# Selection, diagonal and band masks: from matrix products on the scores to minima on the exponentials

### Which function is being tuned?

```python
# D = 2048, H = 16 heads of HD = 128, BS = 64, SEL = 8, WIN = 64; hidden width 8192
s_cmp = einsum(q, k_cmp) * scale                  # k_cmp, v_cmp: means over blocks of 64 tokens
p_cmp = softmax(where(cmp_mask, s_cmp, -1e30)); o_cmp = p_cmp @ v_cmp
sel = top_k(p_cmp + 2.0 * cur_blk, SEL)[1]        # 8 of 32 blocks for each query
slc_mask = blk_sel[..., idx // BS] & causal
s_full = einsum(q, k) * scale
o_slc = softmax(where(slc_mask, s_full, -1e30)) @ v
swa_mask = causal & (idx[:, None] - idx[None, :] <= WIN)
o_swa = softmax(where(swa_mask, s_full, -1e30)) @ v
o = (o_cmp * g_cmp + o_slc * g_slc + o_swa * g_swa) @ Wo
# around it: layer norm with a scale and shift from c @ wmod, residual,
# and a gated feed-forward: (gelu(h @ Wg0) * (h @ Wg1)) @ Wlinear
```

### What does the change do?

A head has 18 slots of scores without any masking product. The selection (now 0 or 2^127, by ScalarE's per-partition scale `tsc` on rows 32 to 63 of T) is stored to DRAM for each half of the queries and read back, each block's row repeated on 64 partitions, into one of eight mask buffers. VectorE takes the minimum of the exponentials and the mask, of the diagonal and `tri`, and of ten pieces of the slots and the band table, which go into a small buffer `PW` for the band's product with the values. Exponentials have eight buffers in place of four, and their products with the values come up to five slots later. Other work shifts with it: two of the last head's value tiles are computed in the last head itself, two of the output weights instead of four are loaded early, the modulation products run over 12 heads instead of 13, the loads of the residual input are spread, and the up-projection has four weight buffers instead of three.

```diff
+BAND = {5 * g + k: [(jl, a, 8 * a + jl) for jl, a in b]
+        for g in range(2) for k, b in enumerate([[(0, 0)], [(0, 1)], [(1, 0), (3, 0)],
+                                                 [(1, 1), (3, 1)], [(2, 0), (2, 1)]])}
...
+PV_AT = {3: [("W", 0), ("W", 1)], 4: [("W", 2), ("W", 3)], 5: [("W", 4), ("D", 0), ("D", 1)],
+         6: [("D", 2), ("D", 3)], 7: [("D", 4)],
+         9: [("W", 5), ("W", 6)], 10: [("W", 7), ("W", 8), ("W", 9)],
+         11: [("D", 5), ("D", 6)], 12: [("D", 7), ("D", 8)], 13: [("D", 9), ("D", 10)],
+         14: [("D", 11), ("D", 12)], 15: [("D", 13)], 16: [("D", 14)], 17: [("D", 15)],
+         18: [("D", 16)], 19: [("D", 17)]}
...
+    MASK_AT.setdefault((2, 3, 4, 4, 5, 6, 7, 8)[_p] if _p < 8 else _p, []).append(_p)
+NP, NM = 8, 8
...
+LATE_V = [("V", H - 1, 1), ("V", H - 1, 3)]
+LATE_SLOTS = 5
...
-        at[16] = [("SC", n, 0)]
-        at[20] = [("T", n, 0)]
-        at[21] = [("T", n, 1)]
+        at[14] = [("SC", n, 0)]
+        at[17] = [("T", n, 0), ("T", n, 1)]
...
+        def store_sel(h, g):
+
+            e.wait_ge(f_evA, ACT_NO[("T", h, g)])
+            cols = slice(g * 512, (g + 1) * 512)
+            e.dma_start(out=sel_dr[h % 2, :, cols], in_=T_sb[32:64, h % 2, cols]
+                        ).then_inc(sel_st, 16)
+            e.wait_ge(sel_st, 16 * (2 * h + g + 1))
+
+        def load_mask(h, p):
+
+            g, segs = SLOTS[p]
+            gs = h * NSL + p
+            if gs >= NM:
+                e.wait_ge(pm_rdy, gs - NM + 1)
+            for (c, q0, wd, c0) in segs:
+                src = sel_dr[h % 2, 2 * c:2 * c + 2, g * 512 + q0:g * 512 + q0 + wd]
+                e.dma_start(out=M_sb[:, gs % NM, c0:c0 + wd],
+                            in_=src.unsqueeze(1).broadcast_to([2, 64, wd])
+                            ).then_inc(m_ld[gs % NM], 16)
...
-        for dc in range(4):
+        for dc in range(2):
             load_wo(dc)
         e.wait_ge(f_full, F_NO[("V", H - 1, 3)] + 1)
-        for dc in range(4, NDC):
+        for dc in range(2, NDC):
             load_wo(dc)
...
-            if kind == "D":
-                for (c, q0, wd, c0) in segs:
-                    qs = slice(g * 512 + q0, g * 512 + q0 + wd)
-                    diag = c < 8 and c >= 4 * g
-                    end = c0 + wd == 512
-                    mm = e.matmul(sb[:, c0:c0 + wd], eexp[:, c * 128:(c + 1) * 128],
-                                  T_sb[:, h % 2, qs], start=False, stop=end and not diag)
-                    if diag:
-                        mm = e.matmul(sb[:, c0:c0 + 128], ident, tri, start=False, stop=end)
...
-            e.wait_ge(wu_ld[hc % 3], 16 * (hc // 3 + 1))
+            e.wait_ge(wu_ld[hc % 4], 16 * (hc // 4 + 1))
...
+            if k == 0:
+                e.tensor_tensor(PW[:, 0, 0, :], heads(P, p), own, ALU.min).then_inc(pw_rdy, 1)
+                e.tensor_tensor(heads(P, p), heads(P, p), tri, ALU.min).then_inc(tri_k, 1)
...
+        def select(h, p):
+
+            gs = h * NSL + p
+            b = gs % NM
+            P = P_sb[gs % NP]
+            m_val[b] += 16 * len(SLOTS[p][1])
+            e.wait_ge(m_ld[b], m_val[b])
+            if p in TRI_SEQ:
+                e.wait_ge(tri_k, 6 * h + TRI_SEQ[p] + 1)
+            elif p in BAND:
+                e.wait_ge(pw_rdy, 10 * h + BSEQ[p] + 1)
+            else:
+                e.wait_ge(p_rdy, gs + 1)
+            e.tensor_tensor(P, P, M_sb[:, b, :], ALU.min).then_inc(pm_rdy, 1)
...
-                if p in WSEQ:
-                    e.wait_ge(p_rdy, gs + 1)
-                    which = 0 if p == 0 else 1
-                    e.tensor_tensor(P_sb[:, gs % 4, :], P_sb[:, gs % 4, :], swam[:, which, :],
-                                    ALU.mult).then_inc(pw_rdy, 1)
+                if p in BAND:
+                    band(h, p)
+                for q in MASK_AT.get(p, ()):
+                    select(h, q)
```

More of the change, by code:

```diff
@@ L21 @@
 CUR = 4194304.0
-KEYOFF = -32768.0
+KEEP = 2.0 ** 127
 EPS = 1e-5
@@ L176, in _small_at @@
     if n < H:
-        at[16] = [("SC", n, 0)]
-        at[20] = [("T", n, 0)]
-        at[21] = [("T", n, 1)]
+        at[14] = [("SC", n, 0)]
+        at[17] = [("T", n, 0), ("T", n, 1)]
     return at
-MG_OF = [("MG", c // 5, 0 if c % 5 < 3 else 1) for c in range(64)]
+MG_OF = [("MG", c * 24 // 64 // 2, c * 24 // 64 % 2) for c in range(64)]
 MG_BLOCKS = {t: [c for c in range(64) if MG_OF[c] == t] for t in MG_OF}
@@ L190, in _pace @@
     tiles = _long_tiles(h)
-    costs = [COST[t[0]] for t in tiles for _ in range(N_MM[t[0]])]
+    slow = 2 if h == H - 2 else 1
+    costs = [COST[t[0]] * (slow if t[0] == "V" else 1) for t in tiles for _ in range(N_MM[t[0]])]
     ends = [int(x) for x in np.cumsum([N_MM[t[0]] for t in tiles])]
     total = sum(costs)
+    nsl = NSL if h < H - 1 else LATE_SLOTS
     counts, done_at, i, acc = [], {}, 0, 0.0
@@ L196, in _pace @@
         n0 = i
-        while i < len(costs) and (acc < total * (p + 1) / NSL - 1e-6 or p == NSL - 1):
+        while i < len(costs) and (acc < total * (p + 1) / nsl - 1e-6 or p >= nsl - 1):
             acc += costs[i]
@@ L263 @@
            for p in range(NSL)}
-WO_BANK = [6 + u % 2 if u < 8 else (6, 7, 4, 5)[u % 4] for u in range(32)]
+_ot = F_BANK[("OT", H - 1, 1)]
+WO_BANK = [6 + u % 2 if u < 8 else (9 - _ot, _ot, 6, 7)[u % 4] for u in range(32)]
 WO_PRIOR = [max([v for v in range(u) if WO_BANK[v] == WO_BANK[u]], default=None) for u in range(32)]
@@ L379, in build_nc @@
     swp = V_(B + 53376, [128, 2, 1024], BF16)
-    P_sb = V_(B + 57472, [128, 4, 512], BF16)
+    P_sb = [V_(B + 57472 + 1024 * i if i < 4 else DD + 4096 + 1024 * i, [128, 512], BF16)
+            for i in range(NP)]
     Tin = V_(B + 61568, [128, 8, 128], BF16)
@@ L423, in build_nc @@
     WM_OFF = [DD + 16384 + 4096 * i for i in range(4)] + [B + 45184, B + 28672, B + 49280, B + 53376]
+    WM_OFF += [C + 12288, C + 28672]
     wm_sb = [V_(o, [128, NDC, 128], BF16) for o in WM_OFF]
-    wo_sb = [V_(DD + 16384 + 4096 * dc if dc < 4 else A + 4096 * dc, [128, NDC, 128], BF16)
-             for dc in range(NDC)]
+    WO_OFF = [DD + 16384, DD + 20480, A, A + 4096] + [A + 4096 * dc for dc in range(4, NDC)]
+    wo_sb = [V_(o, [128, NDC, 128], BF16) for o in WO_OFF]
     x2 = V_(B, [128, NDC, OT], F32)
     h2 = V_(C, [128, 2, NDC, 512], BF16)
-    wu_sb = V_(DD, [128, 3, 2, NDC, 128], BF16)
-    t2 = V_(A + 12288, [128, 2, 512], BF16)
+    wu_sb = V_(DD, [128, 4, 2, NDC, 128], BF16)
+    t2 = V_(A + 8192, [128, 2, 512], BF16)
     x2b = V_(SC0, [128, 2, 512], BF16)
@@ L437, in build_nc @@
     gel = V_(SC0 + 10240, [128, 2, 512], BF16)
-    ones = V_(SC0 + 12288, [128, 128], BF16)
+    ones = V_(SC0 + 12544, [128, 128], BF16)
     act_lo = V_(A, [128, 32, OT], BF16)
     act_hi = V_(B, [128, 32, OT], BF16)
-    WL_OFF = [DD + 24576, DD + 8192, DD + 16384, DD] + [C + 8192 * i for i in range(4)]
+    WL_OFF = [DD + 8192 * i for i in range(4)] + [C + 8192 * i for i in range(4)]
     wl_sb = [V_(o, [128, 32, 128], BF16) for o in WL_OFF]
@@ L472, in load_xo, with swap, masks_ahead @@
             e.dma_start(out=x2[:, dc, :], in_=xoT[:, dc, :]).then_inc(xo_ld[dc], 16)
+        def swap(p):
+            h, i = p // 3, p % 3
+            second = ("Q", h, 1) if i == 0 else ("K", h, 2 * i - 1)
+            e.wait_ge(f_evA, ACT_NO[second])
+            if p >= 2:
+                e.wait_ge(rope_done, p - 1)
+            e.dma_start(out=swp[0:64, p % 2, :], in_=raw[64:128, p % 2, :]
+                        ).then_inc(sw_ld[p % 2], 16)
+            e.dma_start(out=swp[64:128, p % 2, :], in_=raw[0:64, p % 2, :]
+                        ).then_inc(sw_ld[p % 2], 16)
+        def store_sel(h, g):
[14 more added lines that the diff above has]
+                            ).then_inc(m_ld[gs % NM], 16)
+        def masks_ahead(h):
+            store_sel(h, 0)
+            for p in range(5):
+                load_mask(h, p)
+            store_sel(h, 1)
+            for p in range(5, NM):
+                load_mask(h, p)
+        for i in range(3):
+            swap(i)
+        masks_ahead(0)
         for h in range(H):
-            if h == H - 1:
+            if h == H - 2:
                 e.wait_ge(f_full, F_NO[("V", H - 2, 3)] + 1)
@@ L479, in sync_program @@
                     load_xo(dc)
[L480 to L489, removed]
+            swaps = _rope_pos(h)
+            for p in range(NM, NSL):
+                load_mask(h, p)
+                for i in swaps.get(p - NM + 3, ()):
+                    swap(3 * (h + 1) + i)
+            for q in range(NSL - NM + 3, NSL):
+                for i in swaps.get(q, ()):
+                    swap(3 * (h + 1) + i)
+            if h + 1 < H:
+                masks_ahead(h + 1)
         e.wait_ge(f_full, F_NO[("V", H - 1, 3)] + 1)
@@ L493, in sync_program @@
             load_xo(dc)
+        e.wait_ge(s_full, NSL * (H - 1))
+        load_xo(6)
+        e.wait_ge(s_full, NSL * H)
+        load_xo(7)
+        load_xo(8)
```

(78 more changed lines are left out.)

139 lines of the change are left out of this document (61 added, 78 removed).

### What did one profiled run look like?

The page is one execution under the profiler, slowest core; times in us unless marked ns, Lnnn a source line. Parts: engine busy times, 40 slices in busy tenths (PEclk is TensorE's granted clock), DMA queues, the critical chain, the costliest instruction groups (busy, mean ns, idle before and its releaser), DMA issues.

```text
span 2533.6 us, 43447 instructions; the slowest of 8 cores (2521.8 to 2533.6 us)
## 1 busy us (share of the span) xinstructions
PE 2383.1 (94%) x17616; PEld 1324.7 (52%) x17616; DVE 602.2 (24%) x1366; ACT 525.8 (21%) x888; POOL 138.1 (5%) x261
## 2 busy tenths in 40 slices
PE   2468999999999999899899999999999999999999
PEld 2345776667777766644344444444444444444444
DVE  4624333343433333326310000110000110000000
ACT  4402333333333333335200000000000000000000
POOL 1011010000001000100000000000000000000000
PEclk9969999999999999999999999999999999999999
DMA  9977555545444541662434444443443439555520
GB/s 232 239 132 125 89 87 90 102 81 109 85 89 90 108 76 39 126 195 75 83 69 82 73 78 82 85 83 70 80 79 72 84 67 174 117 108 118 116 67 34
DMA packets 60144, 252.57 MB, mean 100 GB/s; under 512 B 7728, under 2 KB 8240, under 8 KB 45616
## 3 DMA queue, kind: packets, MB, share of 16 engines
q0 software_dynamic: 37008, 184.76, 41.7%
q1 hardware_dynamic: 22944, 65.03, 7.8%
HBM read 405.15 MB, written 16.78 MB: 167 GB/s over the span
## 4 chain that ended last, share of the span: by engine, by line
PE 84%; DMA 9%; DVE 4%; issue 1%; ACT 1%; SPq 0%; DVEq 0%; ACTq 0%; POOL 0%; POOLq 0%
PE PS L905 34%; PE PS L921 17%; PE PS L607 10%; PE PS L621 7%; PE PS L700 4%; DMA ARENA<-ARENA 4%; DMA ARENA<-xtok 3%; PE PS L793 2%; PE PS L830 2%; PE PS L801 2%; DMA ARENA<-wmod 2%; PE PS L679 1%; PE PS L753 1%; DVE ARENA L1130 1%; PE PS L634 1%
## 5 line engine op out<-in xcount | busy, mean ns | idle before, releaser
L905 PE MATMUL PS<-ARENA 128*128 128x512 bf16 x4096 | 886.6, 380 | 7.7 <-ACT ARENA L1015 7.7
L905 PEld LDWEIGHTS PS<-ARENA 128*128 128x128 bf16 x4096 | 401.2, 98 | 493.0 <-issue 11.4
L921 PE MATMUL PS<-ARENA 128*128 128x512 bf16 x2048 | 442.2, 379 | 0.0
L607 PE MATMUL PS<-ARENA 128*128 128x512 bf16 x1440 | 345.2, 381 | 0.0
L921 PEld LDWEIGHTS PS<-ARENA 128*128 128x128 bf16 x2048 | 200.4, 98 | 241.6
L999 ACT ACTIVATE ARENA<-PS 128x512 bf16<-128x512 f32 x352 | 210.2, 598 | 471.1 <-PE PS L801 316.4
L1324 DVE TENSOR_TENSOR ARENA<-ARENA,PS 128x512 bf16<-128x512 bf16 x128 | 88.0, 688 | 780.3 <-ACT ARENA L1049 780.3
L621 PE MATMUL PS<-ARENA 128*128 128x128 bf16 x4096 | 256.0, 220 | 0.0
L1049 ACT ACTIVATE ARENA<-PS 128x512 bf16<-128x512 f32 x128 | 76.4, 598 | 788.9 <-PE PS L905 788.5
L621 PEld LDWEIGHTS PS<-ARENA 128*128 128x128 bf16 x4096 | 237.8, 98 | 2.5 <-issue 0.5
L607 PEld LDWEIGHTS PS<-ARENA 128*128 128x128 bf16 x1440 | 133.0, 98 | 129.4 <-issue 3.2
(11 more groups left out here) (106 smaller groups left out, 1264.2 us busy)
## 6 DMA issues: line engine op xcount, KB each, us to landing
ARENA<-wu POOLq DMA_DIRECT2D x64, 1024.0 KB, 7.8
ARENA<-wmod POOLq DMA_DIRECT2D x96, 512.0 KB, 12.8
ARENA<-wl POOLq DMA_DIRECT2D x32, 1024.0 KB, 9.0
ARENA<-wqkv POOLq DMA_DIRECT2D x48, 512.0 KB, 10.1
ARENA<-xtok SPq DMA_DIRECT2D x16, 1024.0 KB, 18.4
ARENA<-ARENA SPq DMA_DIRECT2D x96, 128.0 KB, 3.6
ARENA<-wo POOLq DMA_DIRECT2D x16, 512.0 KB, 21.0
ARENA<-xoT SPq DMA_DIRECT2D x16, 512.0 KB, 11.4
```

The costliest lines, as they stand in the source:

```text
L607: mm = e.matmul(bank(F_BANK[t]), wqkv_sb[:, n % 2, part, dc, :], hT[:, dc, i * 512:(i + 1) * 512], start=(dc == 0), stop=(dc == NDC - 1))
L905: mm = e.matmul(bank(2 * ((k + 2) % 4) + proj), wu_sb[:, hc % 3, proj, dc, :], h2[:, hf, dc, :], start=(dc == 0), stop=(dc == NDC - 1))
L921: mm = e.matmul(bank((2 * dc + hf + 4) % 8), wl_sb[u % 8][:, hl, :], act_at(part * 32 + hl)[:, hf * 512:(hf + 1) * 512], start=(part == 0 ...
```

### What were the times without the change?

| | before |
|---|---|
| median of 3 runs (lowest to highest) | 2534.44 us (2532.37 to 2534.79) |
| profiled execution: time; span of its slowest core | 2535.14 us; 2533.6 us |
| TensorE matmul busy | 2383.1 us, 94% |
| VectorE, ScalarE, GpSimd busy | 602.2, 525.8, 138.1 us |
| DMA queue of the weights (software) | 37008 packets, 184.76 MB, 41.7% of 16 engines' span |
| DMA queue of SyncE (hardware) | 22944 packets, 65.03 MB, 7.8% of 16 engines' span |

### What was expected?

TensorE was taken to bound the head loop: from 2534 us, 86 us less for work leaving TensorE, 8 us more for delays and a further 6 us less gave 2450 us, range 2434 to 2478.

### Did it help?

The kernel now needs 28.8% more time.

The change made the kernel slower: 3264.84 us (median; 3262.74 the lowest) against 2534.61 us, a ratio of 1.288 (95% interval 1.2855 to 1.2905), 730 us more. One execution of the changed kernel and some of the others fell into a state in which one die is slower; they are left out of all ratios and sums here.

A forecast was written before the change was run, and what follows sets the result against it.

The forecast's parts named there:

- The work that leaves TensorE: Head loop: selection products, band score products and diagonal products removed, 5.4 us a head, 86 us in 16 heads.
- VectorE's price: Head loop: 18 minima at 0.424 us, 16 small ones at 0.2 us, four multiplications fewer; about 9 us more on some 22.
- the sentence that priced the mask traffic: Head loop: masks add some 2.3 MB a head, roughly 46 GB/s beside 96; a 128 KB copy lands in 3.6 us.
- The 8 us allowed for late masks: Whole kernel: 8 us in all for late masks, rotations delayed behind mask loads, and output weights that arrive later.
- A store, a load and the evacuation fit into about 8 us: Each head: store, load and evacuation fit into the slots between T and the first minimum, about 8 us.
- The way to the other side: Head loop: mask loads saturate DMA engines or hold the queue; some 58 us a head, 2580 us in all; slower 0.06.
- The last head, where 7 us of idle time were to be filled: Last head: its 7 us of idle time between 1010 and 1060 us is partly filled by two moved value tiles.
- The fourth weight buffer: Up-projection: a fourth weight buffer may give 1 or 2 us.

### Why was the prediction wrong?

The prediction was 2450 us, in a range of 2434 to 2478; measured were 3264.84 against 2534.61 us.

The main cause is that each mask load ran on two of the 16 DMA engines, in the middle of an in-order queue on which the rest of the head waits. A mask load's source is two rows repeated 64 times, and a load is dealt to engines by its outermost dimension, here 2. Alone, such loads took 12.0% of the engines' time. Even with seven eighths of the weight bytes left out, the 24 loads of a head held the queue for 47 us, nearly the 49.6 us that TensorE would need for the head (55.0 before, less 5.4), and stores, swaps and the next selection came on top in the same chain; with the weights whole they held it for 68 us, and the head took 102. With the loads cut in two so that 64 is outermost, and nothing else changed, the kernel took 2888 us, 377 of the 730 us less; the same cut loads with 2 outermost took 3301 us (13.5% of the engines), with 4 outermost 2977 us (23.7%). The Trainium skill, DMA: Bandwidth & Descriptors, section Why a DMA increments its semaphore by 16 and not by 1, states that a load uses the largest number of engines up to 16 that divides the slowest dimension of both its patterns. The traces agree: 2 of 16 would be 12.5% and 4 of 16 would be 25%. With 64 outermost the trace shows more than four engines at work (up to five tenths of the 16 in slices of 0.25 us), but no run shows all 16.

The other half of the loss has three parts that hide each other, and their sizes depend on the order in which they are taken away. First, once the loads were spread, the second store of a head's selection, issued 13 us after the first, fell into the burst of weight loads and took 19 us to land with the queue behind it (in the changed kernel it came later and landed in 4 us); with both stores first the kernel took 2745 to 2758 us. Second, the swaps for the next head's rotation stood in the same queue behind the mask loads, and the next selection behind the swaps. Moved to ScalarE's queue they saved 197 us on the changed kernel, but no clear amount once the loads were spread and the stores first (2732 us, the intervals overlap). Third, the masks and the weights for the coming head want the DMA engines at the same time: with the loads spread, the stores first and the swaps moved, weights had 72.5% and masks 20.5% of the engines for 30 us at the start of a head. With all three mended, seven eighths of the weight bytes of the head loop left out for the last, the kernel took 2565 to 2576 us, 1.0123 of before, still not faster.

Point by point:

- The work that leaves TensorE: 5.4 us a head was predicted. With the loads spread, the stores first, the swaps moved and most weight bytes left out, TensorE was busy for 48.2 and 49.2 us in heads of 52.9 and 53.6 us, against 54.9 of 55.0 before: 5.7 to 6.7 us less, a little high for missing records. This term was right as work. But the head with everything mended became only 1.7 us shorter (53.3 against 55.0), since TensorE stood idle for some 4 us in it; and in the changed kernel nothing of it shows, since TensorE stopped being the limit: it was busy in 55% of the head loop.
- VectorE's price: 0.424 us for a minimum was right (0.422), and some 31 us a head in all as well (29.3). VectorE did not lack time; it lacked masks.
- The step that failed is the sentence that priced the mask traffic: "some 2.3 MB a head, roughly 46 GB/s beside 96", with a landing of 3.6 us taken from the 128 KB copy that swaps halves. It treated GB/s as a share of all 16 engines and took a load of the same size for a load of the same kind. The swap copies 64 partitions, so 64 is its outermost dimension; the mask load has 2. In the changed kernel a swap moved at 231 GB/s (899.4 to 900.6 us), mask loads at 48. And the sum let the loads run beside the rest of the head, where they stood in line with it: 68 us of mask loads, 8.5 us for two stores to land, and 20 us from the last swap through rotation and top 8 to the next store followed one another. The 8 us allowed for late masks in the whole kernel became some 47 us in each head (102 against 55).
- "A store, a load and the evacuation fit into about 8 us": the first store alone took 4.4 us from its issue to the first load's, and the eight mask loads after it held the queue for 36 us.
- The way to the other side was named, a queue held up and VectorE standing before each minimum, with 58 us a head and 2580 us, and given little weight (0.06 for slower). Its mechanism is what happened, though the engines were not saturated (35% busy over a head); its size was 102 us a head.
- The last head, where 7 us of idle time were to be filled: TensorE worked for 23.5 of 100 us there. The second store of that head's selection was issued into the burst of output weights, and its masks could not be loaded until it had landed, 58 us later. This burst was left whole in all runs, and moving it was not tried.
- The fourth weight buffer was to give 1 or 2 us: the idle time before the up-projection's products fell from 7.7 to 3.5 us.

What stays open is how the four parts add up in the changed kernel itself: the runs give an order of removal (377, about 137, about 19, about 158 us, with 39 us left over), and another order gives other sizes, as the weights alone (261 us) and the swaps alone (197 us) show.

### What carries over to other kernels?

Price a DMA by a trace row of a load with the same pattern, not of the same size: look at the outermost dimension of both its sides, and write a broadcast so that its large count is outermost (64 in place of 2 saved 377 us here). A DMA share that stays at a flat 12% while a queue is hardly ever empty says that the loads run on few engines, not that there is bandwidth to spare. Before work moves from the busiest engine to data that goes through DRAM, follow the ring from the producer through store, queue, load and consumer back to the producer, and ask what else stands in that queue and what burst meets it.

### What did the runs show of the hardware that was not expected?

- The issuing instruction itself stretches when its loads are slow: a mask load's issue took 0.48 us at the least, 0.96 us in the median and up to 32.0 us, and everything behind it in the queue waited that long. Half loads with 64 outermost took 0.6 us to issue in the median, and the 48 of a head still filled 36 us of the queue.
- Beside a burst of weights, 61 packets of SyncE's queue passed in 10 us against 555 of GpSimd's. If the 61 go through two engines, that is 30 an engine against 35: packet by packet in turn, each small packet behind a large one. The Trainium skill, DMA: Bandwidth & Descriptors, section Queues, rings and completion order, states that each engine takes turns between the queues it has work for. The counts agree with that.
- TensorE came back slower from its wait. After it had been idle from 954 us on, its granted clock stood at 0.50 from 965 to 970 us, which is 1.2 of 2.4 GHz, and nine 512-column products then took 4.05 us, where nine took 2.10 us at the full clock 20 us earlier. Over the head from 843 to 945 us the granted clock was 0.77 on average.
